# A two-layer gated cross-attention kernel: the seam between attention and FFN written out, the down product cut to integers on ScalarE, its loop reordered, and a shorter routing chain

**Profiler page.** The page is one execution under the profiler, slowest core; times in us unless marked ns, Lnnn a source line. Parts: engine busy times, 40 slices in busy tenths (PEclk is TensorE's granted clock), DMA queues, the critical chain, the costliest instruction groups (busy, mean ns, idle before and its releaser), DMA issues.

```text
span 1282.2 us, 20367 instructions
## 1 busy us (share of the span) xinstructions
PE 1199.4 (94%) x6791; PEld 1018.2 (79%) x6791; DVE 818.2 (64%) x2400; ACT 575.7 (45%) x1349; POOL 358.4 (28%) x307
## 2 busy tenths in 40 slices
PE   7899999999999999999999999969999888789992
PEld 6788898888988898889888888847877665567771
DVE  6667667667676766676767666766878688531113
ACT  4545555455445554545545545433443323233340
POOL 5413023122121321312302312123333133165551
PEclk8999999999999999999999999989999998899996
DMA  7001001000000100101100000011223227233425
GB/s 262 1 34 50 1 34 50 1 33 16 33 33 0 49 10 23 49 0 33 49 0 33 0 1 1 25 27 53 74 74 94 74 74 265 104 99 127 132 79 197
DMA packets 37447, 73.51 MB, mean 57 GB/s; under 512 B 6098, under 2 KB 22482, under 8 KB 35349
## 3 DMA queue, kind: packets, MB, share of 16 engines
q1 hardware_dynamic: 30708, 56.33, 13.0%
q0 software_dynamic: 4960, 12.33, 3.1%
q10 hardware_dynamic: 1728, 4.20, 0.9%
HBM read 64.45 MB, written 12.32 MB: 60 GB/s over the span
## 4 chain that ended last, share of the span: by engine, by line
PE 54%; DVE 24%; issue 10%; ACT 6%; POOL 4%; DMA 1%; SPq 1%; DVEq 0%; ACTq 0%; POOLq 0%
PE bank L335 13%; PE bank L337 12%; PE bank L336 12%; PE bank L1873 4%; ACT probs L773 3%; DVE iq L1258 3%; DVE probs L1116 2%; PE bank L1621 2%; PE bank L1891 2%; DVE k_junk L1073 2%; PE bank L1757 2%; DVE row_max L1089 2%; DVE pt_lo L1103 1%; POOL k_rstd L556 1%; PE bank L1563 1%
## 5 line engine op out<-in xcount | busy, mean ns | idle before, releaser
L773 ACT ACTIVATE probs<-bank,exp_bias,q_rstd 128x256 f32<-128x256 f32 x256 | 141.2, 562 | 144.8 <-DVE exp_bias L1097 144.8
L1108 DVE TENSOR_TENSOR o_lo<-bank,o_hi 128x512 fp32r<-128x512 f32 x64 | 44.3, 692 | 185.8 <-ACT o_hi L766 185.7
L335 PE MATMUL bank<-wkv_hi,kv_src_lo 128*128 128x256 f32 x512 | 146.3, 286 | 1.7 <-DVE kv_src_lo L1141 1.7
L337 PE MATMUL bank<-wkv_hi,kv_src_hi 128*128 128x256 f32 x512 | 146.1, 285 | 0.0
L336 PE MATMUL bank<-wkv_lo,kv_src_hi 128*128 128x256 f32 x512 | 146.0, 285 | 0.0
L560 POOL TENSOR_TENSOR q_rstd<-q_var,minus_half 128x8 f32<-128x8 f32 x32 | 52.4, 1637 | 302.8 <-DVE q_var L1076 302.8
L762 ACT ACTIVATE pt_hi<-bank 128x512 fp32r<-128x512 f32 x128 | 69.5, 596 | 115.8 <-PE bank L1621 115.8
L335 PE MATMUL bank<-wo_hi,o_lo 128*128 128x512 f32 x256 | 105.4, 412 | 1.0 <-DVE o_lo L1108 1.0
L335 PE MATMUL bank<-wq_hi,kv_src_lo 128*128 128x512 f32 x256 | 103.2, 403 | 0.8 <-POOL wq_lo L545 0.8
L337 PE MATMUL bank<-wo_hi,o_hi 128*128 128x512 f32 x256 | 102.8, 402 | 0.0
L336 PE MATMUL bank<-wo_lo,o_hi 128*128 128x512 f32 x256 | 102.1, 399 | 0.0
(11 more groups left out here) (261 smaller groups left out, 3116.3 us busy)
## 6 DMA issues: line engine op xcount, KB each, us to landing
weights<-r_w SPq DMA_DIRECT2D x16, 768.0 KB, 8.9
wq_raw<-wq SPq DMA_DIRECT2D x8, 1024.0 KB, 4.8
wo_raw<-wo SPq DMA_DIRECT2D x8, 1024.0 KB, 4.8
wkv_raw<-wkv SPq DMA_DIRECT2D x8, 512.0 KB, 3.4
gu_raw<-w_gate SPq DMA_DIRECT2D x10, 256.0 KB, 3.3
gu_raw<-w_up SPq DMA_DIRECT2D x10, 256.0 KB, 3.5
wd_raw<-w_down SPq DMA_DIRECT2D x10, 256.0 KB, 3.8
x_sb<-x SPq DMA_DIRECT2D x4, 512.0 KB, 9.7
```

The source lines that it names most:

```text
L335: eng.matmul(out_ap, a_lo, b_hi, start=start, stop=False)
L337: return eng.matmul(out_ap, a_hi, b_hi, start=False, stop=stop)
L773: act.activation(probs[:, h, :], scores_ps[h // 2][:, (h % 2) * 256:(h % 2) * 256 + 256], ACT.Exp, bias=exp_bias[:, h:h + 1], scale=q_rstd ...
L1108: dve.tensor_tensor(o_lo[:, par, :], o_ps[:, :], o_hi[:, par, :].bitcast(F32), ALU.subtract)\
```

**Old kernel.**

| Quantity | Before |
|---|---|
| three runs, median | 1288.28 us |
| the profiled execution's own time | 1284.16 us |
| its span in the trace | 1282.2 us |
| TensorE busy | 1199.4 us (94%) |
| VectorE / ScalarE / GpSimd busy | 818.2 / 575.7 / 358.4 us |
| TensorE busy, 840 to 860 and 860 to 880 us | 14.29 and 15.85 of 20 us; clock 0.93 and 0.83 of full |
| TensorE busy, 900 to 920 us | 20.00 of 20 us; clock 1.00 |
| TensorE busy, 1020 to 1040 / 1040 to 1060 / 1060 to 1080 us | 17.45 / 16.98 / 16.69 of 20 us |
| VectorE busy, the same three | 16.57 / 17.42 / 16.60 of 20 us |
| ScalarE busy, the same three | 5.00 / 6.57 / 5.75 of 20 us |
| TensorE busy, 1080 to 1100 / 1100 to 1120 us | 15.90 / 15.15 of 20 us |
| TensorE busy, 1160 to 1240 us | 20.00 of every 20 us |
| one down product's pass of ScalarE, 128x512 out of PSUM | 0.60 us |
| VectorE's passes for one tile's truncation: L1273, L1276, L1279, L1285 | 0.42, 0.69, 0.69, 0.42 us |
| GpSimd's sign pass L649 for one tile | 1.29 us |
| the gated sum into x, L1288 | 0.75 us |
| the ScalarE entry of 1.28 us ahead of SiLU (L879) and of the router's Exp (L960) | 1.28 us |
| VectorE's router steps, group choice (L1351 to L1362) | 0.20 us each, some 0.22 apart |
| GpSimd's adds of the shared rows, L676, two tiles ahead of the first gather | 2.53 us |

**Computes.**

```python
def trunc8(v): return trunc(clip(v * 128, -128, 127))
# 1: grouped-query attention, 32 heads over 8 key heads of 128; keys of context and x (256)
n = layernorm(x)
q = rms_norm(heads(n @ Wq)); k = rms_norm(heads(cat(ctx, n) @ Wk)); v = heads(cat(ctx, n) @ Wv)
x = x + tanh(g_xattn[0]) * (softmax(q @ k.T / sqrt(128)) @ v) @ Wo
# 2: ternary FFN, inner width 1376, truncated to integers twice
xf = layernorm(x) / 128
inter = trunc8(silu(xf @ w_gate.T) * (xf @ w_up.T))
x = x + tanh(g_ffn[0]) * trunc8(inter @ w_down.T)
# 3: attention over the context's rows
x = x + tanh(g_xattn[1]) * softmax(ctx @ layernorm(x).T / sqrt(128), over ctx rows) @ ctx   # as the reference has it
# 4: 16 experts of inner width 128, 2 per token out of the best 2 of 4 groups, and a shared one of 256
n = layernorm(x); s = softmax(n @ router_w + router_b) + router_bias
keep = the 2 groups (of 4 experts) with the largest maximum of s; pick the 2 largest s in them
x = x + tanh(g_ffn[1]) * (sum over picks of s * expert(n) + shared(n))
```

**Modification.** The last two tiles of the last attention group leave the loop and are written out on TensorE, ScalarE and VectorE, with the layer norm transposes spread among them; the first half of the first FFN chunk (tokens 0 to 511) is put between the last transposes, ahead of the loop over chunks. The truncation of the down product, which was two ScalarE passes, four VectorE passes and one GpSimd pass, becomes four ScalarE passes (Relu of both signs into int32, then half of that into int8) and one more gated sum of VectorE. In the loop over tiles, each tile's steps are put in another order on all four engines, the down product is cut at other chunks, the shared expert's first parts are cut up and spread among the last steps, and ScalarE's last layer norm copy comes one step later. The router picks its groups by counting the groups above each, instead of twice taking the largest; the order vector is made earlier. Four of the eight shared-expert rows are added to x by VectorE straight out of PSUM.

```diff
+        tr_end, at[0] = at[0], tr_at
+        twice = put("twice", [P, 2, 2 * D], I32)
+        whole = put("whole", [P, 2, 2 * D], I8)
...
-            def down_sign(t):
-                k, cols = INNER + t, slice(t % 2 * D, t % 2 * D + D)
-                pool.wait_ge(inter_step, k * 4 + 3)
-                pool.wait_ge(sign_ready, k * 2 + 2)
-                pool.tensor_tensor(tr_int[:, cols], tr_v[:, cols], tr_sign[:, cols], ALU.mult).then_inc(inter_step, 1)
-
...
-            for n in range(3):
-                hidden_low(n)
+            hidden_low(0)
+            for e in range(SHARED):
+                outer_low(e)
+            hidden_low(1)
+            hidden_low(2)
             add_shared(0)
             add_shared(1)
             hidden_low(3)
-            add_shared(2)
-            add_shared(3)
...
             groups(act, one_group)
-            pt_high(G * NB - 1)
+            last = G * NB - 1
+            exps(last - 1, NB - 2)
+            gu_high(0, 0, P)
+            xt_high(0)
+            o_high(last - 2, 1)
+            pt_high(last - 1)
+            xt_high(1)
+            exps(last, NB - 1)
+            o_high(last - 1, 0)
+            pt_high(last)
+            xt_high(2)
+            o_high(last, 1)
+            xt_high(3)
             xt_high(4)
-            o_high(G * NB - 1, 1)
...
-            def down_magnitude(t):
+            def down_whole(t):
+
                 cols = slice(t % 2 * D, t % 2 * D + D)
                 act.wait_ge(down_done, t + 1)
-                act.wait_ge(iq_ready, INNER + t - 1)
-                act.activation(tr_abs[:, cols], bank[4 + t % 2][:, :], ACT.Abs, scale=128.0).then_inc(sign_ready, 1)
-                act.activation(tr_sign[:, cols], bank[4 + t % 2][:, :], ACT.Sign, scale=-1.0).then_inc(sign_ready, 1)
+                if t < 2:
+                    act.wait_ge(iq_ready, INNER + t - 1)
+                else:
+                    act.wait_ge(x2_ready, 2 * (t - 1))
+                for side, sign in enumerate((1.0, -1.0)):
+                    act.activation(twice[:, side, cols], bank[4 + t % 2][:, :], ACT.Relu, scale=256.0 * sign,
+                                   bias=cut_bias[:, 0:1]).then_inc(down_cut, 1)
+                for side, sign in enumerate((1.0, -1.0)):
+                    act.wait_ge(down_cut, 4 * t + 1 + side)
+                    act.activation(whole[:, side, cols], twice[:, side, cols], ACT.Identity, scale=0.5 * sign,
+                                   bias=cut_bias[:, 1 + side:2 + side]).then_inc(down_cut, 1)
 
             def copy_logits(half):
                 act.wait_ge(router_done, half + 1)
                 act.activation(logits_t[:, half, :], route_bank[half][0:E, :], ACT.Copy).then_inc(logits_copied, 1)
 
-            down_magnitude(0)
-            for s in range(NB + 2):
+            for s in range(NB + 3):
+                if s < NB:
+                    down_whole(s)
                 if 0 <= s - 1 < NB:
                     ln_high(2 * NB + s - 1, q3[:, :, :])
+                if s == NB:
+                    copy_logits(0)
+                if 0 <= s - 3 < NB:
+                    t = s - 3
+                    ln_high(t, xt_hi[:, :, t * P:t * P + P], 1)
+                    act.dma_start(rows_dram[t * P:t * P + P, :], moe_rows[:, t % 2, :]).then_inc(rows_stored[t % 2], 16)
+                if 0 <= s - 1 < NB:
                     act.wait_ge(sim_bias_ready, s)
                     if s >= 2:
                         act.wait_ge(context_done, s - 1)
                     act.activation(sim[:, :], bank[6][:, 0:P], ACT.Exp, bias=sim_bias[:, :], scale=CTX_SCALE,
                                    accum_out=sim_sum[:, :]).then_inc(sim_exp, 1)
-                if s + 1 < NB:
-                    down_magnitude(s + 1)
-                if s == NB:
-                    copy_logits(0)
-                if s == NB + 1:
...
+            hidden_high(0)
             copy_logits(1)
-            hidden_high(0)
+            act.wait_ge(router_step, 4)
+            act.activation(r_score[:, :, :], r_score[:, :, :], ACT.Exp).then_inc(router_exp, 1)
             silu_of(1)
...
+            bias_of(last - 1, NB - 2)
+            last_rows(0)
+            last_rows(1)
+            last_stats(3)
+            add_last_y(4)
+            normalise(last - 1)
+            maxima(last)
+            o_low(last - 2, 1)
+            bias_of(last, NB - 1)
+            last_rows(2)
+            pt_low(last - 1)
+            last_stats(4)
+            xt_low(0)
+            normalise(last)
             add_last_y(5)
+            o_low(last - 1, 0)
+            last_rows(3)
+            last_stats(5)
             pt_low(last)
-            xt_low(4)
-            ln_rows_of(NB + 5, 5)
+            last_rows(4)
+            xt_low(1)
+            xt_low(2)
             add_last_y(6)
             o_low(last, 1)
+            xt_low(3)
+            last_stats(6)
+            xt_low(4)
+            last_rows(5)
+            add_last_y(7)
+            last_stats(7)
+            last_rows(6)
             xt_low(5)
-            ln_rows_of(NB + 6, 6)
-            add_last_y(7)
+            last_rows(7)
             xt_low(6)
...
-            def down_whole(t):
-
-                k, cols = INNER + t, slice(t % 2 * D, t % 2 * D + D)
-                dve.wait_ge(iq_ready, k)
-                dve.wait_ge(sign_ready, k * 2 + 1)
...
-                                         op0=ALU.is_gt, op1=ALU.subtract).then_inc(inter_step, 1)
             def down_add(t):
 
-                k, cols = INNER + t, slice(t % 2 * D, t % 2 * D + D)
-                dve.wait_ge(inter_step, k * 4 + 4)
-                dve.tensor_scalar(tr_int[:, cols], tr_int[:, cols], 127.0, -128.0, ALU.min, ALU.max)\
-                   .then_inc(iq_ready, 1)
-                dve.wait_ge(iq_ready, k + 1)
-                dve.scalar_tensor_tensor(out=x_sb[:, t, :], in0=tr_int[:, cols], scalar=gate_rows[:, 2:3],
-                                         in1=x_sb[:, t, :], op0=ALU.mult, op1=ALU.add).then_inc(x2_ready, 1)
-                dve.wait_ge(x2_ready, t + 1)
+                cols = slice(t % 2 * D, t % 2 * D + D)
+                for side in range(2):
+                    dve.wait_ge(down_cut, 4 * t + 3 + side)
+                    dve.scalar_tensor_tensor(out=x_sb[:, t, :], in0=whole[:, side, cols], scalar=gate_rows[:, 2:3],
+                                             in1=x_sb[:, t, :], op0=ALU.mult, op1=ALU.add).then_inc(x2_ready, 1)
...
-                if s < NB:
-                    down_whole(s)
+            for s in range(NB + 3):
                 if 0 <= s - 2 < NB:
                     add_context(s - 2)
+                if s < NB:
+                    down_add(s)
                 if 0 <= s - 1 < NB:
                     sim_max_of(s - 1)
-                if 0 <= s - 3 < NB:
-                    router_in_low(s - 3)
+                if 0 <= s - 2 < NB:
+                    ln_rows_of(s - 2, s - 2, 1)
                 if 0 <= s - 1 < NB:
                     sim_norm(s - 1)
                 if s < NB:
-                    down_add(s)
-                if 0 <= s - 2 < NB:
-                    ln_rows_of(s - 2, s - 2, 1)
-                if s < NB:
                     ln_rows_of(2 * NB + s, s)
-
-
...
-                step(dve.tensor_reduce(order[:, :], tri[:, :, :], AX.X, ALU.add))
-                step(dve.tensor_scalar(order[:, :], order[:, :], -1.0, float(E), ALU.mult, ALU.add))
                 step(dve.tensor_reduce(r_gmax[:, :, :], by_group(r_score), AX.X, ALU.max))
-                two_largest(r_gmax[:, :, :], EG, r_grest[:, :, :], r_gwork[:, :, :], r_gfirst[:, :, :], r_keep[:, :, :])
+                other = r_gmax[:, :, :].unsqueeze(2).broadcast_to([P, NB, EG, EG])
+                own = spread(r_gmax[:, :, :], EG)
+                step(dve.tensor_tensor(r_same[:, :, :, :], other, own, ALU.is_equal))
+                step(dve.tensor_tensor(r_same[:, :, :, :], r_same[:, :, :, :],
+                                       tri[:, 0:EG, 0:EG].unsqueeze(1).broadcast_to([P, NB, EG, EG]), ALU.mult))
+                step(dve.tensor_tensor(r_over[:, :, :, :], other, own, ALU.is_gt))
+                step(dve.tensor_tensor(r_over[:, :, :, :], r_over[:, :, :, :], r_same[:, :, :, :], ALU.add))
+                step(dve.tensor_reduce(r_above[:, :, :], r_over[:, :, :, :], AX.X, ALU.add))
 
             def router_choice():
 
 
-                step(dve.tensor_scalar(r_low[:, :, :], r_keep[:, :, :], -1.0, -LOW, ALU.add, ALU.mult))
-                step(dve.tensor_tensor(by_group(r_masked), by_group(r_score), spread(r_keep[:, :, :], E // EG),
-                                       ALU.mult))
-                step(dve.tensor_tensor(by_group(r_masked), by_group(r_masked), spread(r_low[:, :, :], E // EG),
-                                       ALU.add))
+                step(dve.tensor_scalar(r_low[:, :, :], r_above[:, :, :], EG_KEPT - 0.5, LOW, ALU.is_gt, ALU.mult))
...
+            def add_shared(t):
```

(177 more changed lines are left out.)

111 lines of the change are left out of this document (42 added, 69 removed).

**Outcome.** The kernel now needs 3.1% less time.

The changed kernel takes 1248.07 us (median of four runs, 1245.99 to 1249.21) against 1287.67 us (four runs, 1285.10 to 1289.25): a ratio of 0.9693, 95% interval 0.9671 to 0.9714, or 39.6 us less. The gain is about twice the one forecast.

The account below looks back on a forecast made before the run. TensorE was taken to bound the kernel nearly everywhere, so only its idle time could go: about 7, 9 and 5 us at three seams, 21 us, kept as 20, giving 1268 us, range 1258 to 1281.

Parts of the forecast that it names:

- three seams: End of the first attention, loop over tiles, and routing, where TensorE waits; gains of about 7, 9 and 5 us.
- the first seam: End of the first attention: written-out last tiles put ready work where TensorE waited, about 7 of 11.8 us won back.
- the loop's 9 us: Loop over tiles: with less VectorE work per tile and the reordering, about 9 of 13.5 us of TensorE waits go.
- the discount: Over all stages: 21 us cut to 20, since waits closed on one side partly open on another.
- the chain of ScalarE's exponentials and VectorE's passes: End of the first attention: this chain remains, so only about 7 us of the 11.8 was taken.
- The filler that the forecast counted: End of the first attention: first FFN half, 24 matmuls, about 5.5 us at the 0.23 us step, put where TensorE waited.
- because VectorE is busy 16.6 to 17.4 of 20 us: Loop over tiles: VectorE's load given as reason for TensorE's waits of 7.1, 3.9 and 2.5 us; 1.5 us less per tile.
- GpSimd's 1.29 us leave the latency: Loop over tiles: GpSimd's 1.29 us per tile drop out of the latency; no separate gain was given.
- Routing: 5 us: Routing: TensorE waits 4.9 us for chosen experts and 2.8 us for first gathered columns; 5 us taken as gain.
- about ten steps: Routing: the router's chain loses about ten steps of 0.2 to 0.3 us.
- The way to end slower: Loop over tiles: ScalarE's four passes delay exponentials, or Relu/Exp turns cost 1.28 us twice per tile; about 1296 us; slower 0.06.

**Why the prediction was wrong: the idle TensorE time at three seams was easier to win back than forecast, and in the loop for another reason.**

The forecast was 20 us; 39.6 us were measured, of which 34.7 us lie between the two profiled executions. The main cause is that TensorE, which bounds the kernel, stands idle less at three seams: 39.9 us of idleness there became 12.2 us, 27.7 us less, with the same matmuls. These matmuls also took 6.0 us less themselves (1199.4 us busy before, 1193.4 after), and the forecast, which named the low granted clock at the end of the attention, set down nothing for it. As the traces read, the idleness came largely from the fixed order of the engines' programs, in which an instruction that had to wait stood ahead of work that was ready: on VectorE and GpSimd at the end of the attention, on TensorE in the loop over tiles. The forecast of 20 us had the seams right. Its step that failed is the size of the first seam, 7 us where 13.4 were measured; the loop's 9 us, where the traces show 11.6, had the wrong reason too. Of the 19.6 us by which the forecast fell short, 6.4 lie in the first seam, 2.6 in the loop and 1 in the discount; some 9 us lie where the forecast had no term or in the spread of the timings, told under the discount below.

**The end of the first attention: 7 us were taken of 11.8 us of waits, and 13.4 us were there.** The step that failed was that the chain of ScalarE's exponentials and VectorE's passes would remain and keep the rest. With the old end put back the kernel took 1261.48 us against 1248.07. Of the 13.3 us by which the traces show this stage shorter, 10.9 are idleness (14.3 us before, 3.4 after) and 2.4 are TensorE's busy time, at a mean granted clock of 0.97 instead of 0.92. Behind the wait of 2.95 us that ended at 837.87 us, TensorE's steps took 0.43 us each instead of 0.23 (matmuls starting at 840.28, 840.71 and 841.14 us against 843.11, 843.34 and 843.56): the lower of the two levels, which cost time beyond the wait. And the chain was not made of passes alone. VectorE's timeline of the kernel before (start, length, engine, line, operation; in brackets the idle time ahead and what ended it):

```profile
834.25 0.15 DVE L1018 TENSOR_SCALAR ln_var<-ln_mv 128x1 f32<-128x1 f32 x1
837.18 1.16 DVE L1027 TENSOR_SCALAR first_rows<-x_sb,ln_mv,ln_rstd 128x512 f32<-128x512 f32 x2 [2.78 <-POOL ln_rstd L532]
...
838.92 1.28 DVE L1089 TENSOR_REDUCE row_max<-bank 128x2 f32<-128x512 f32 x2
...
845.81 0.69 DVE L1108 TENSOR_TENSOR o_lo<-bank,o_hi 128x512 fp32r<-128x512 f32 x1 [4.35 <-ACT o_hi L766]
...
846.62 1.14 DVE L1116 TENSOR_SCALAR probs<-probs,row_inv 128x256 f32<-128x256 f32 x4
```

VectorE stands idle twice, 7.1 us in all, and each time the next link of the attention's chain is ready behind it: the scores for `row_max` were written by 834.9 us, and the exponentials for `probs` were done by 843.8 us. The first wait is GpSimd's order, which has twelve small passes of the routing maps ahead of the inverse root (GpSimd's timeline, before):

```profile
833.89 0.24 POOL L507 IOTA pos_row<- 128x128 f32 x1
...
836.59 1.79 POOL L532 TENSOR_TENSOR ln_rstd<-ln_var,minus_half 128x1 f32<-128x1 f32 x3
```

In the changed kernel GpSimd's twelve passes come later (from 843.67 us on), the maxima come before the layer norm rows and the probabilities before `o_lo`, and VectorE is not idle at any of these rows:

```profile
835.38 1.28 DVE L1103 TENSOR_REDUCE row_max<-bank 128x2 f32<-128x512 f32 x2
...
837.84 1.00 DVE L1041 TENSOR_SCALAR first_rows<-x_sb,ln_mv,ln_rstd 128x512 f32<-128x512 f32 x2
...
840.62 3.25 DVE L1130 TENSOR_SCALAR probs<-probs,row_inv 128x256 f32<-128x256 f32 x4
...
844.99 0.68 DVE L1122 TENSOR_TENSOR o_lo<-bank,o_hi 128x512 fp32r<-128x512 f32 x1
```

From 840 to 860 us VectorE is busy for 18.23 us, against 12.60 before. The filler that the forecast counted, the first FFN half between the last transposes, is 5.0 us of the 13.4: with it alone put behind them the kernel took 1253.10 us. The other 8.4 us are the written-out order; how they divide between GpSimd's, VectorE's and TensorE's was not run. The forecast also summed only the two longest waits, 11.8 us, of 14.3 us of idleness in that stretch.

**The loop over tiles: 9 us, "because VectorE is busy 16.6 to 17.4 of 20 us".** The size was not far off: from the first to the last down product the trace got shorter by 11.6 us, 8.4 of them idleness and 3.1 busy time, at a granted clock of 1.00 instead of 0.97. The reason was wrong. With the new truncation alone in the kernel before, VectorE's busy time fell from 52.84 of 68 us to 42.35 of 66, TensorE's idle time only from 9.4 to 9.0 us, and a step of the loop took 9.5 us, no less than the 9.2 of before; the kernel took 1283.98 us against 1285.91. With the new order and the old truncation that stretch took 60.2 us, where it takes 66.5 with neither and 54.9 with both, and TensorE was idle for 5.0 us; with both, for 0.2 us. A VectorE that is busy for 80% was no proof that its load set the step.

As the traces read, the old order put the transposes of a tile's layer norm rows first in the step, and they waited, with the step's first half of ready down products behind them; the new order puts eight of those matmuls, 1.8 us, ahead of the transposes. That one move was not run apart from the rest of the new order.

Once the order was new, the shorter truncation was worth 5.3 us more in this stretch. About 4.0 us of that are two waits in the loop's first steps, behind which VectorE stood idle 1.40 and 1.38 us for GpSimd's sign pass: the length of the old chain, which the forecast had named ("GpSimd's 1.29 us leave the latency") and not priced. The rest falls in later steps of 8.30 us, against 7.73, in which VectorE was busy for 7.90 us: there its load does count.

**Routing: 5 us, and 5.2 us were measured** with the whole stage as before (1253.29 us). That the number came out was luck in part, for the parts were named wrongly. The router's shorter chain, "about ten steps", is worth 0.4 us (1248.51 us with the old group choice), which is inside the spread of the runs, since VectorE's result now comes 0.85 us before TensorE asks for it. With that choice put back the wait of 4.9 us for the chosen experts was 0.8 us, so most of it went by the order: shared-expert products stand ahead of it, and the logits and their Exp come earlier; which of these counts most was not run. The wait for the gathered columns was not ended by the gather: in the chain of the kernel before it hung on ScalarE, whose copies of shared rows waited for GpSimd's sums (start, length, what):

```profile
1138.66 2.49 POOL x_sb L676 x2
...
1141.23 0.69 ACT s_rows L912
1141.92 0.50 ACT x_cols L977
```

Four of these rows now go from PSUM into x on VectorE, and the wait is 0.2 us. That reading is the traces'; this piece was not run alone.

**The discount: 21 us were cut to 20, "since waits closed on one side partly open on another".** From seam to seam they did not: 13.4 and 5.2 us of the runs and the 11.6 us of the loop in the trace stand side by side. Inside the last stage they did: TensorE's wait for `moe_rows` behind the last down product grew from 1.9 to 4.5 us, and a wait of 2.0 us for `at_pos` is new and absent with the old routing stage, so the 5.2 us are what was left after it. What is left of the 39.6 us, some 9 us, is split by the traces alone: 1.5 us between the FFN and the first down product, where the old kernel waited for the last integers and the new one starts on ten of eleven chunks; some 3 us in the loop's last steps and behind the first routed product (6.6 + 1.7 us there, less the 5.2 us of the routing run), the 1.7 at a granted clock of 1.00 instead of 0.91 in the first 20 us; and 4.9 us by which the medians lie further apart than the two profiled executions. No run isolates these.

**The way to end slower did not come.** Its fear was a table entry of 1.28 us on ScalarE for each turn from Relu to Exp. The loop after has one entry, of 1.28 us at 999.24 us, ahead of its first Exp, and ScalarE's four passes per tile take 1.27 and 1.33 us in pairs; ScalarE is busy for 30.52 of 57 us.

**What to carry to other kernels.**

When the bounding engine waits, look at what stands behind the waiting instruction, in its own program and in that of the engine it waits for: where that is ready, another order may win back much of the wait, however long the chain looks. A helper's high busy share is not evidence that its load sets the step; relieve it in the old order before counting on the relief. Here the gains of the bounding engine's different stages added up, so discount each by its own reason and not their sum. And where waits come with a low granted clock, set down the work that ran slowly as well as the idle time.

**What the runs showed of the hardware.**

A pass of VectorE over one SBUF operand took more than four times its usual time while a large pass of GpSimd ran. The longest wait left in the changed kernel, 3.0 us, hangs on that (timeline, 1046 to 1056 us):

```profile
1047.17 0.85 POOL L543 TENSOR_TENSOR ln_rstd<-ln_var,minus_half 128x1 f32<-128x1 f32 x1 [1.59 <-DVE ln_var L1032]
...
1047.44 0.55 DVE L1041 TENSOR_SCALAR moe_rows<-x_sb,ln_mv,ln_rstd 128x512 f32<-128x512 f32 x1
...
1052.19 2.35 POOL L648 TENSOR_TENSOR e_lo<-s_raw,e_hi 128x1024 fp32r<-128x1024 f32 x1
1052.43 2.40 DVE L1041 TENSOR_SCALAR moe_rows<-x_sb,ln_mv,ln_rstd 128x512 f32<-128x512 f32 x1
...
1054.97 1.08 PE L1557 MATMUL bank<-ident,moe_rows 128*128 128x128 f32 x4 [3.02 <-DVE moe_rows L1041]
```

The same pass takes 0.55 us at 1047.44 and 2.40 us at 1052.43, ending 0.3 us after GpSimd's own pass (1052.19 + 2.35 = 1054.54). The Trainium skill, "SBUF — State Buffer", section "SBUF: two separate sides", says that VectorE and GpSimd share one pair of SBUF ports under an exclusive lock, and that when a VectorE operation in a two-port mode, or with two SBUF inputs, meets a GpSimd operation, the later of the two blocks for the other's whole instruction; by that rule the pass could end only after 1054.54, and the trace agrees. It does not agree at 1047.44, where the same pass ran in 0.55 us inside a GpSimd pass over a 128x1 tile that had started before it (1047.17, 0.85 us): as far as GpSimd's spans in the trace can be trusted, which are rough, a pass this small did not hold it up. That the pass runs in a two-port mode no row here shows. The four passes of `probs` that took 3.25 us at 840.62 above, 1.14 us before, read the same way: the last of them took 2.45 of the 3.25 us, and GpSimd has a pass of 2.44 us from 841.28 on. No run moved GpSimd's passes alone.
